# Reordered start, last two tiles side by side, and a larger GpSimd share in a one-layer language-model tower

## The diff under test

In the prelude, clearing the rings and one part of splitting lora_B go from DVE to ACT, the factor 2 moves into the addition that forms h, the largest entry of Wo times norm_w becomes the product of the two largest entries, and the first gathered row group is split alone. The order of gathers, weight splits and constants changes. In the pipeline the splitting of gathered LoRA rows is made in two places. Iteration 32 computes the chunks of tiles 30 and 31, in two banks, and their states are no longer kept; eleven of the idle PE products of the last iterations become four, and twelve are put into iterations -1, 0 and 1. In the SiLU stage POOL takes 640 elements of each half, the last included, in a buffer of its own.

```diff
...
+        def chunk_bank(g, c):
+            return kv_bank if is_tile(g, c, TILES - 2) else lo_bank
...
+            pool.memset(minus_half[:], -0.5).then_inc(consts_ready, 1)
...
@@ -597,13 +617,13 @@
...
+            pool.tensor_copy(idx_slot[:].unsqueeze(2), idx_by_slot[:, :, 0:1]).then_inc(slot_ready, GT)
             pool.wait_ge(lora_slots_ready, 1)
-            gather_lora(range(GT))
-            pool.tensor_copy(idx_slot[:].unsqueeze(2), idx_by_slot[:, :, 0:1]).then_inc(slot_ready, GT)
+            gather_lora([0])
             pool.wait_ge(slot_ready, GT)
             gather(0)
+            gather_lora((1, 2, 3))
             gather(1)
-            constants()
...
                     pool.tensor_tensor(rstd[:, (u + 1) % 2, norms], vareps[:, (u + 1) % 2, norms],
                                        minus_half[:, norms], ALU.pow).then_inc(rstd_ready, 1)
                 if fixed(g) and GT * g + u == 0:
-                    gather_lora((2, 3))
+                    gather_lora((0, 1, 2))
                     gather(3)
-                if fetch:
+                elif fixed(g) and GT * g + u == 1:
+                    gather_lora([3])
+                    gather(0)
+                    gather(1)
+                elif fetch:
...
-                if due(g, c):
+                if state_due(g, c):
...
+                    causal_mask()
                     gather(2)
                     lora_slots(1)
                     pool.wait_ge(lora_slots_ready, 2)
-                    gather_lora((0, 1))
                 if u > 0 and due(g, 0) and due(g, 2 * GT):
                     if fixed(g) and g == 0 and u == 1:
                         pool.wait_ge(lora_slots_ready, 3)
...
-            for c in range(HALVES - 1):
+            for c in range(HALVES):
...
+            act.wait_ge(lora_b_loaded, 16)
+            copy(lora_b_stack[0:32, :], top_half(lora_b2[0:32, :])).then_inc(lora_b_ready, 1)
+            for cleared, value in ((state, 0.0), (state_new, 0.0), (v_ring, 1.0)):
+                flat = cleared.rearrange("p a b c -> p (a b c)")
+                copy(flat, ones[:, 0:1].to_broadcast([P, flat.shape[1]]), value).then_inc(rings_cleared, 1)
+            for n, rows in ((1, slice(32, 64)), (3, slice(64, 96))):
+                act.wait_ge(lora_b_rest, n)
+                copy(lora_b_stack[rows, :], top_half(lora_b2[rows, :])).then_inc(lora_b_ready, 1)
+            def high_weights(which):
                 act.wait_ge(attn_scales_ready, 1)
-                for n in range(4):
+                for n in which:
...
+                if is_tile(g, u, TILES):
+                    square(u - 2)
...
+                if due(g, c) and not (fixed(g) and GT * g + c >= TILES - 2):
+                    square(c)
...
+                if fixed(g) and GT * g + u == 0:
+                    high_weights(ATTN_W_ORDER[3:])
...
+                if is_tile(g, u, TILES):
+                    square(u - 1)
...
-            act.wait_ge(share_ready, HALVES - 1)
...
-            def scale_lora_b():
-                dve.wait_ge(lora_b_loaded, 16)
-                link(dve.tensor_scalar(lora_b2[0:96, :], lora_b2[0:96, :], LORA_SCALING, None, ALU.mult))
-                dve.tensor_copy(lora_b_stack[0:32, :], top_half(lora_b2[0:32, :]))
-                for rows in (slice(32, 64), slice(64, 96)):
-                    link(dve.tensor_tensor(lora_b2[rows, :], lora_b2[rows, :], top_half(lora_b2[rows, :]),
-                                           ALU.subtract))
-                link(dve.tensor_copy(lora_b_stack[32:64, :], top_half(lora_b2[32:64, :])))
-                link(dve.tensor_tensor(lora_b2[64:96, :], lora_b2[64:96, :], top_half(lora_b2[64:96, :]),
-                                       ALU.subtract))
-                dve.tensor_copy(lora_b_stack[64:96, :], top_half(lora_b2[64:96, :])).then_inc(lora_b_ready, 1)
+                dve.tensor_tensor(lora_stack[:, tiles, :, 2], copies(rest), copies(rest_top), ALU.subtract
+                                  ).then_inc(done, 1)
+            def part_first_row():
+                dve.wait_ge(lora_gathered[0], 16)
+                part_rows(0, slice(0, 1), first_rest_ready)
+                part_rest(0, slice(0, 1), first_rest_ready, first_row_parted)
+            def part_lora(n):
+                first = 1 if fixed(n) and n == 0 else 0
+                for u in range(first, GT):
+                    dve.wait_ge(lora_gathered[u], n * 16 + 16)
+                part_rows(n, slice(first, GT), lora_rest_ready)
+            def part_lora_rest(n):
+                part_rest(n, slice(1 if fixed(n) and n == 0 else 0, GT), lora_rest_ready, lora_parted)
+            def largest_weight(n):
+                dve.wait_ge(attn_w_loaded[n], 16)
+                dve.tensor_reduce(maxima[:, n:n + 1], attn_nat[:, n], AX.XY, ALU.max, apply_absolute_value=True)
...
-            for cleared, value in ((state, 0.0), (state_new, 0.0), (v_ring, 1.0)):
-                dve.memset(cleared, value).then_inc(rings_cleared, 1)
-            scale_lora_b()
-            for n in range(3):
-                dve.wait_ge(attn_w_loaded[n], 16)
-            dve.tensor_reduce(maxima[:, 0:3], attn_nat[:, 0:3], AX.XY, ALU.max, apply_absolute_value=True)
-            dve.wait_ge(attn_w_turned, 4)
+            largest_weight(Q)
+            dve.wait_ge(lora_b_loaded, 16)
+            rest_1, rest_2 = slice(32, 64), slice(64, 96)
+            dve.tensor_tensor(lora_b2[rest_1, :], lora_b2[rest_1, :], top_half(lora_b2[rest_1, :]),
+                              ALU.subtract).then_inc(lora_b_rest, 1)
+            dve.tensor_tensor(lora_b2[rest_2, :], lora_b2[rest_2, :], top_half(lora_b2[rest_2, :]),
+                              ALU.subtract).then_inc(lora_b_rest, 1)
+            largest_weight(K)
+            dve.wait_ge(lora_b_rest, 2)
+            dve.tensor_tensor(lora_b2[rest_2, :], lora_b2[rest_2, :], top_half(lora_b2[rest_2, :]),
+                              ALU.subtract).then_inc(lora_b_rest, 1)
+            largest_weight(V)
+            largest_weight(O)
             dve.wait_ge(norm_loaded, 16)
-            dve.tensor_scalar(wo_normed, banks[3].rearrange("p (k n) -> p k n", k=KD), norm_col, None, ALU.mult
-                              ).then_inc(wo_normed_ready, 1)
-            dve.wait_ge(wo_normed_ready, 1)
-            dve.tensor_reduce(maxima[:, 3:4], wo_normed, AX.XY, ALU.max, apply_absolute_value=True
+            dve.tensor_reduce(maxima[:, NORM:NORM + 1], norm_col, AX.X, ALU.max, apply_absolute_value=True
                               ).then_inc(maxima_ready, 1)
-            pick_largest(4, turn_bank)
             dve.wait_ge(pads_ready, 1)
-            part_lora(0)
...
+                link(dve.tensor_scalar(exp, to.bitcast(I32), 0x7F800000, 0x7F800000, ALU.bitwise_and,
                                        ALU.bitwise_xor))
-                link(dve.tensor_scalar(exp, exp, 23, None, ALU.logical_shift_left))
                 return dve.tensor_scalar(to, exp.bitcast(F32), 2.0**13, None, ALU.mult)
...
+            def powers_back(back, back_also):
+                exp = EXP[:, 0:back.shape[1]]
+                link(dve.tensor_scalar(exp, exp, 0x7F800000, None, ALU.bitwise_xor))
+                return dve.tensor_scalar(back, exp.bitcast(F32), 2.0**-14 * back_also, None, ALU.mult)
...
+                dve.wait_ge(attn_scales_ready, 1)
+                link(powers_back(FROM_F16_ATTN, 1.0 / NORMED_TO_F16))
+                for s, once in ((TO_F16_ATTN, 2.0**-14), (FROM_F16_ATTN, 2.0**14 * NORMED_TO_F16)):
+                    last = dve.tensor_scalar(s[:, O:O + 1], s[:, O:O + 1], s[:, NORM:NORM + 1], once, ALU.mult, ALU.mult)
+                last.then_inc(attn_scales_ready, 1)
+            attn_scales()
...
-                                   ffn_maxima_read))
+                link(powers_of_two(spare_scores[:, 0:3], MIN_SCALE * QMAX_W, TO_F16, ffn_maxima_read))
+                link(powers_back(FROM_F16, 1.0))
...
-            weight_steps = {0: first_maxima, 2: first_steps, 3: second_maxima, 4: second_steps, 6: third_maxima,
+            weight_steps = {1: first_maxima, 2: first_steps, 3: second_maxima, 4: second_steps, 6: third_maxima,
...
+                if i == TILES:
+                    tile_wait(dve, scores_done, g, u - 1)
+                    mask_scores(0)
...
-                                      lora_out.unsqueeze(1), ALU.add).then_inc(h_ready, 1)
+                    dve.scalar_tensor_tensor(out=h_all[:, at(g * GT + c, 1), :], in0=lora_out.unsqueeze(1),
+                                             scalar=LORA_SCALING, in1=base_ring[:, c % GT:c % GT + 1, :],
+                                             op0=ALU.mult, op1=ALU.add).then_inc(h_ready, 1)
...
+                if i == TILES:
+                    mask_scores(1)
+                    sum_of_squares(g, u - 2)
                 norm_variances(g, u)
                 if i == -1:
-                    low_attn_weights((1, 2))
```

(151 more changed lines are left out.)

115 lines of the change are left out of this document (44 added, 71 removed).

## The computation

```python
def reference(x, base_weight, lora_A, lora_B, Wq, Wk, Wv, Wo, norm_w, w_gate, w_up, w_down):
    h = base_weight[x] + (lora_A[x] @ lora_B) * 2.0
    h = h + attn(layernorm(h))
    return h + ffn(layernorm(h))

# attn: causal linear attention, no softmax: q, k, v = x Wq.T, x Wk.T, x Wv.T
#   o = (q . running sum of k v)  / max(|q . running sum of k|, 1)
#   o = rmsnorm(o per head) * norm_w;  result = o Wo.T
# ffn: qdq16 is 16-bit rounding with one scale for the whole tensor, from its largest value
#   x = qdq16(x); up = qdq16(x w_up.T); gate = qdq16(x w_gate.T)
#   sig = round_u16(sigmoid(gate)); gate = qdq16(gate * sig)
#   result = qdq16(gate * up) w_down.T       (weights rounded to 4 bits in blocks of 32)
```

## The kernel as it stood

| | |
|---|---|
| time, median of 3 runs (lowest, highest) | 573.71 us (572.27, 574.28) |
| the profiled execution's own time | 573.21 us |
| its span | 571.4 us |
| busy PE / DVE / ACT / POOL | 92% / 75% / 66% / 38% |
| granted PE clock, mean | 0.996 |
| PE busy in the first five 5 us stretches | 1.01, 3.45, 1.29, 1.50, 4.47 us |

### One profiled run, no edit

How to read it: one execution, slowest core, us unless ns; L and a number is a source line. 1 busy time by engine, 2 the same in 40 slices (tenths; PEclk the granted TensorE clock), 3 DMA queues, 4 the chain that set the end, 5 groups by cost and what they waited for, 6 DMA issues and landing times.

```text
span 571.4 us, 12108 instructions
## 1 busy us (share of the span) xinstructions
PE 522.9 (92%) x3943; PEld 347.3 (61%) x3943; DVE 430.2 (75%) x854; ACT 376.7 (66%) x730; POOL 217.1 (38%) x259
## 2 busy tenths in 40 slices
PE   3689999999999998998689999999998999899997
PEld 2367787778787887886434444443333444368886
DVE  7668888888888888887534555699998999925542
ACT  1446666767676766554446566899993977599770
POOL 6566677777776775444200000255551000000000
PEclk9999999999999999999989999999999999999999
DMA  3511111111111110100000000000000000023533
GB/s 101 176 39 39 31 38 30 38 37 37 37 37 28 37 37 31 30 20 20 18 2 0 1 0 0 1 0 0 0 0 1 1 0 0 0 75 111 171 125 108
DMA packets 18993, 20.86 MB, mean 37 GB/s; under 512 B 2704, under 2 KB 17680, under 8 KB 18960
## 3 DMA queue, kind: packets, MB, share of 16 engines
q1 hardware_dynamic: 16160, 16.01, 8.5%
q0 software_dynamic: 2560, 4.33, 3.1%
q10 hardware_dynamic: 240, 0.10, 0.1%
HBM read 12.04 MB, written 8.39 MB: 36 GB/s over the span
## 4 chain that ended last, share of the span: by engine, by line
PE 63%; DVE 15%; issue 10%; POOL 7%; ACT 4%; DVEq 1%; DMA 0%; POOLq 0%; ACTq 0%
PE side_ps L1632 7%; PE scores_ps L1566 3%; PE scores_ps L1700 3%; PE scores_ps L1705 3%; PE scores_ps L1701 3%; PE side_ps L1700 3%; PE side_ps L1701 3%; PE side_ps L1705 3%; POOL big L675 3%; PE side_ps L1677 2%; PE side_ps L1526 2%; PE side_ps L1584 2%; PE side_ps L1789 2%; PE side_ps L1617 2%; PE side_ps L1788 2%
## 5 line engine op out<-in xcount | busy, mean ns | idle before, releaser
L681 ACT ACTIVATE big<-side_ps 32x66 f32<-32x66 f32 (+4 forms) x265 | 81.1, 320 | 58.7 <-PE side_ps L1584 15.6
L681 ACT ACTIVATE quant<-big,scales 128x1536 int16<-128x1536 f32 (+3 forms) x52 | 75.7, 1464 | 13.2 <-DVE scales L980 13.2
L643 POOL TENSOR_TENSOR onorm<-sumsq,minus_half 128x8 f32<-128x8 f32 x32 | 53.3, 1667 | 32.6 <-DVE sumsq L1250 32.6
L1632 PE MATMUL side_ps<-big 128*128 128x33 f32 x512 | 59.8, 272 | 0.0
L1632 PEld LDWEIGHTS side_ps<-big 128*128 128x128 f32 x512 | 59.7, 192 | 0.0
L1329 DVE TENSOR_REDUCE absmax<-big 128x1 f32<-128x1536 f32 (+1 forms) x32 | 55.9, 1749 | 2.5 <-DVE big L1389 1.6
L681 ACT ACTIVATE big<-side_ps,scales 128x256 f32<-128x256 f32 x96 | 38.6, 472 | 26.4 <-PE side_ps L1526 25.7
L1216 DVE TENSOR_TENSOR big<-scores_ps,xregion 128x512 f32<-128x512 f32 x64 | 43.6, 682 | 0.6 <-PE scores_ps L1566 0.6
L668 POOL TENSOR_SCALAR gate_hi<-quant 128x512 f32<-128x512 int16 x15 | 9.3, 618 | 81.2 <-ACT quant L681 79.0
L1700 PE MATMUL scores_ps<-xregion,up_hi 128*128 (+1 forms) x96 | 36.5, 380 | 3.6 <-DVE up_absmax L1336 2.3
L1700 PE MATMUL side_ps<-xregion,up_hi 128*128 (+1 forms) x96 | 36.5, 380 | 2.8 <-DVE up_absmax L1336 2.8
(11 more groups left out here) (187 smaller groups left out, 1399.9 us busy)
## 6 DMA issues: line engine op xcount, KB each, us to landing
h_kept<-big SPq DMA_DIRECT2D x32, 128.0 KB
xregion<-h_kept SPq DMA_DIRECT2D x8, 512.0 KB, 4.0
out_h<-xregion SPq DMA_DIRECT2D x16, 256.0 KB, 2.3
xregion<-in_L_ffn_w_up SPq DMA_DIRECT2D x1, 768.0 KB, 5.2
xregion<-in_L_ffn_w_gate SPq DMA_DIRECT2D x1, 768.0 KB, 7.1
xregion<-in_L_ffn_w_down SPq DMA_DIRECT2D x1, 768.0 KB, 8.8
big<-in_L_tok_lora_A,lora_slot POOLq DMA_INDIRECT x32, 2.4
big<-in_L_tok_base_weight,idx_slot POOLq DMA_INDIRECT x32, 2.8
```

What stands on the lines that cost most here:

```text
L643: pool.tensor_tensor(onorm[:, c % 2], sumsq[:, c % 2], minus_half[:], ALU.pow).then_inc(onorm_ready, 1)
L681: return act.activation(dst, src, ACT.Copy, scale=scale)
L1632: last = pe.matmul(lo_bank[:, h * DV:(h + 1) * DV], probs[:, c % 2, h % HG, h // HG], v_ring[:, c % GT, h], start=False, stop=(h == H - 1) ...
```

## Measured

The edit hardly moved the run time (-0.39%).

The changed kernel takes 570.56 us (median of 8 runs, 568.73 to 571.84) beside 572.19 us for the kernel before (8 runs): a ratio of 0.9961, 95% interval 0.9945 to 0.9976. It is faster, by a sixth of what was forecast, and the time lies outside the stated range. The profiled execution took 570.16 us with a span of 568.3 us; the one of before was 1 us slower than its own median, so the two traces stand 3.1 us apart where the medians stand 1.6 us apart. Of the 15 runs of the kernel before that stand beside two of the experiments, one was in a slower state (616.7 us, mean granted clock 0.838); the ratios leave it out, and without it their median is 573.00 us and not 573.35 us.

A forecast was written before the change was run, and what follows sets the result against it. It took no engine as full at the start, PE as full in three loop iterations of four, DVE as limiting the fourth and SiLU's end. 5 + 1.8 + 1.2 + 1.6 = 9.6 us, less small new waits, gave 564.5 us, range 560 to 569.

The forecast's parts named there:

- the 9.6 us of the sum: Whole kernel: savings of 5 at the start, 1.8 in the loop, 1.2 around iteration 33 and 1.6 in SiLU.
- the start: Before the loop: first LoRA transposition near 9.5 us, first key-value product near 15 us; 5 us saved, 3 to 7.
- The drain: Last iterations: the chunk moves to iteration 32, in place of idle products and waiting there; 1.2 us saved.
- The 1.2 us in iteration 33: Iteration 33: normed tile ready at 271.07 us, turned at 272.31 us because the chunk held PE; 1.2 us goes.
- The rival that the forecast named: Around iteration 33: seven fewer idle products lower PE's clock, costing 12 us, about 576 us; chance of slower 0.03.
- The loop: Every fourth iteration: PE's wait for DVE loses the row split's second half, 0.3 us in six groups; 1.8 us saved.
- SiLU: SiLU stage: DVE sets the end; 128 elements fewer save 2 us, of which ACT's pace leaves about 1.6 us.
- that wait: Last SiLU half: it now waits for POOL, which eats what its shorter DVE pass gives.

## Looking back

### Why the prediction was wrong

The kernel became faster, as forecast, but by 1.6 us (572.19 to 570.56 us) and not by the 9.6 us of the sum. The main cause is the new drain, the stretch in which the last tiles leave the pipeline: it was to save 1.2 us and takes 4.3 us more, of which 1.7 us are found again in the stage behind it. The second cause is the start, which saved 2.1 us instead of 5. Point by point:

- **The drain was to give 1.2 us; it costs about 2.5 to 3.6 us, and this is the main cause.** The forecast took the chunk (the attention output of one tile) out of iteration 33 and put it "in place of idle products and waiting" in iteration 32, counting TensorE's time only; that the move could make another engine late was put at nothing. From the scores of iteration 32, the last ones, to the first gate product the changed kernel takes 33.73 us and the one before 29.41 us. With the old drain put back alone the changed kernel takes 566.94 us instead of 570.56 us; with the new drain alone the old kernel takes 575.92 us beside 573.00 us (ratio 1.0050, interval 1.0031 to 1.0069).
- **The step that was missing is on GpSimd.** The change puts the root for the chunk of tile 30 (1.64 us, needed only in iteration 33) ahead of the root for the second norm of tile 28 (0.56 us), whose input was ready at 258.67 us. TensorE stands idle for 1.42 us in iteration 32, and in the profiled execution it goes on at half pace: two transpositions 0.69 us for 0.42, six products 1.49 us for 0.82. With these two roots swapped and nothing else, the kernel takes 567.85 us: 2.7 of the 3.6 us, though the two intervals (0.9911 to 0.9948 and 0.9945 to 0.9976) just touch. By the traces the wait is 1.5 us of it: the turning of the tile begins 5.37 us after the scores and not 6.91. The rest lies in how much of the drain runs at the lower clock, and that the wait brings the lower clock is not shown. The Trainium skill, in "Perfetto Trace Analysis", section "Tensor Engine Instruction (MATMUL, LD_WEIGHTS)", says that GpSimd takes its instructions strictly in order; the trace agrees, with the second root starting at 260.29 us as the first ends.
- **The 1.2 us in iteration 33 did not come either.** The forecast read that the normed tile was ready 1.24 us before TensorE, held by the chunk, turned it. Without the chunk iteration 33 takes 8.25 us instead of 7.81, and with the roots in the right order still 7.95 us. The chunk had filled a wait: with the roots swapped TensorE idles 3.03 us for VectorE, which is splitting weights for 2.04 us, and 1.25 us for the normed tile. The tile is turned 0.7 us earlier, and products at half pace behind it cost 0.85 us.
- **The rival that the forecast named did happen, but smaller.** It was said that with fewer idle products the clock could fall for the weight turning and the first gate group, for 12 us. The granted clock was 0.66, 0.75 and 0.57 in the stretches from 260 to 275 us, at 1.2 GHz for part of each, where before it was 1.00; the turning of weights that ends iteration 33 took 2.77 us instead of 1.47. But the fall before the change, in the gate stage (0.66 from 290 to 295 us), vanished, and the gate stage took 69.27 us instead of 71.01. And idle products did not hold the clock: ten of them put back gave 569.09 us, not clear of the changed kernel by its interval, with the clock at 0.67 from 270 to 280 us; with the right order as well they gave a ratio of 0.9917, not to be told from the 0.9929 of the order alone. On what does let the clock fall, the section "A second HAM failure mode: psum-queue depth-cycling" in "TensorE: Matmul & The Clock Gate" of the Trainium skill says that short idle times between groups of products make the gate swing. The trace agrees in that the slow stretches of the drain come with such waits (1.42 us, then 2.59 us). But a wait does not bring one each time: in the kernel without idle products at its start the same wait of 1.42 us was followed by the full pace. What places the slow stretches stays open.
- **The start was to give 5 us; it gave 2.1 us.** The first LoRA transposition came at 8.99 us (forecast: 9.5), but the first key-value product at 16.50 us (forecast: 15), since TensorE turns the next tile's LoRA rows before the first normed tile, and those rows are split until 14.34 us. The twelve idle products had no visible part: without them the kernel takes 570.90 us. A further 1.0 us went between the scores of iterations 1 and 2, 6.45 us apart instead of 5.48: the block maxima of the up weights, 1.74 us on VectorE, moved there from iteration 0, and the split of the normed tile waits behind them, with TensorE idle for 0.81 us. This last is read from the trace; no run took it back.
- **The loop was to give 1.8 us and gave 2.6.** The lead grew from 2.12 to 4.68 us over iterations 2 to 32, typically with the iteration of the row split at 7.44 us instead of 8.22 and the next at 7.50 instead of 7.33. The mechanism, a shorter wait for VectorE, was right, its size low.
- **SiLU was to give 1.6 us and gave 1.0** (the lead grew from 2.10 to 3.10 us). VectorE's period fell from 4.46 to 4.32 us, as forecast, and in the last half its final maximum waits 0.85 us for GpSimd's product. The forecast had named that wait; it took back more than the shorter pass gave, as the lead shrank from 3.44 us at the last multiplication to 3.10 us.

By the trace the parts are 2.1 + 2.6 − 4.3 + 1.7 + 1.0 = 3.1 us between two single executions; the medians say 1.6 us. Against the 9.6 us of the sum that is 6.5 us too little: 3.8 us from the drain with the gate stage behind it, 2.9 us from the start, 0.6 us from SiLU, less 0.8 us that the loop gave beyond its forecast. The direction came out right although the term of the drain had the wrong sign, because the others outweighed it. The 1.7 us found again in the gate stage stood in no term of the forecast; they hid part of the drain's loss, and that was luck.

### What to carry to other kernels

When work of two steps is put side by side to free one engine, follow it through every engine that serves it: a small engine that works in program order can put a result that nobody waits for ahead of one that everybody waits for. Order each engine's list by when the result is needed, not by which tile is older. Taking work off an engine saves nothing where that work filled a wait: look for what the engine will wait for next. Then look at the neighbouring stages' clock too, since a slow stretch can move from one stage to another and hide a part of the loss; and see the same code in a second execution before an edit is credited with a change of pace.

### What the runs showed that was not expected

- The half clock moves about: one stretch in the gate stage before (0.66 from 290 to 295 us); several stretches in the drain of the changed kernel; one in the drain and none in the gate stage with the old drain in the changed kernel; one in iteration 33 and one across the start of the gate stage (0.61 and 0.71 from 280 to 290 us) with the roots swapped. In the profiled run of the old kernel with the new drain alone (577.6 us, the slowest of its ten) it fell in the start as well, with 0.69 from 30 to 35 us, and products of 512 columns followed each other at 0.43 us instead of 0.22. Such a stretch costs about 1.6 us: the scores of iterations 1 and 2 were 7.03 us apart there and 5.48 us in the kernel before. No run tells what places it.
- Idle products placed just as a wait ends are on the path: with six of them the turning of a tile began 6.62 us after the scores instead of 5.37.
- For the first 20 us of the kernel before the profile shows a granted clock of 1.00, yet its first 512-column products at 20 us follow each other at 0.43 us, the pace of 1.2 GHz. Durations were the surer sign of the clock there.
